# Moving one ScalarE table load ahead of the q normalisation in the steady loop of a decoder layer

**Profiler page.** The page is one execution under the profiler, slowest core; times in us unless marked ns, Lnnn a source line. Parts: engine busy times, 40 slices in busy tenths (PEclk is TensorE's granted clock), DMA queues, the critical chain, the costliest instruction groups (busy, mean ns, idle before and its releaser), DMA issues.

```text
span 1326.6 us, 34598 instructions
## 1 busy us (share of the span) xinstructions
PE 1242.1 (94%) x13319; PEld 796.5 (60%) x13352; DVE 1129.6 (85%) x1960; ACT 800.1 (60%) x1565; POOL 656.8 (50%) x700
## 2 busy tenths in 40 slices
PE   4778999999999999999999999999999999999864
PEld 4655556666656666666566666665666666556421
DVE  7889888888888888888888888888888889889885
ACT  3334567566666766666667666666666665666541
POOL 6767345654544445445444454454444553444332
PEclk9889999999999999999999999999999999999987
DMA  7655332222232222222222222223312222221222
GB/s 244 167 134 139 84 77 52 57 59 56 73 71 72 50 49 59 64 68 72 72 72 48 54 55 64 69 71 72 72 40 54 61 72 64 60 75 35 64 54 52
DMA packets 137331, 97.09 MB, mean 73 GB/s; under 512 B 108112, under 2 KB 110160, under 8 KB 136400
## 3 DMA queue, kind: packets, MB, share of 16 engines
q1 hardware_dynamic: 137168, 94.87, 28.4%
HBM read 37.16 MB, written 8.39 MB: 34 GB/s over the span
## 4 chain that ended last, share of the span: by engine, by line
PE 78%; DVE 7%; issue 4%; POOL 3%; ACT 3%; DMA 3%; SPq 1%; POOLq 0%; ACTq 0%; DVEq 0%
PE bank_b L549 15%; PE bank_a L549 8%; PE bank_y L603 7%; PE bank_y L667 7%; PE bank_a L539 7%; PE rt L618 5%; PE rt L568 4%; PE rt L631 4%; PE bank_o L637 4%; PE bank_b L658 4%; PE bank_a L658 4%; PE bank_o L595 2%; PE bank_y L587 2%; PE bank_y L582 1%; PE bank_o L649 1%
## 5 line engine op out<-in xcount | busy, mean ns | idle before, releaser
L3011 POOL TENSOR_TENSOR gmem<-gmem,unit_g 128x1024 bf16<-128x1024 bf16 x64 | 126.0, 1970 | 245.0 <-DVE unit_g L1512 245.0
L1459 DVE TENSOR_REDUCE negm<-rt 128x16 f32<-128x2048 f32 x64 | 146.3, 2285 | 5.4 <-PE rt L618 2.6
L2433 ACT ACTIVATE pT<-rt 128x2048 f32<-128x2048 f32 x64 | 120.1, 1876 | 26.2 <-PE rt L631 20.4
L549 PE MATMUL bank_a<-mix_r,w_Wr 128*128 128x128 f32 x1024 | 124.5, 281 | 0.9 <-POOL mix_r L2970 0.9
L667 PE MATMUL bank_y<-w2q,gmem 128*128 128x512 bf16 x479 | 113.7, 388 | 12.1 <-DMA gmem<-gmem 9.7
L549 PEld LDWEIGHTS bank_a<-mix_r,w_Wr 128*128 128x128 f32 x1024 | 119.9, 196 | 7.8 <-issue 7.7
L603 PE MATMUL bank_y<-w_Wo,yT 128*128 128x512 f32 x256 | 117.8, 603 | 4.0 <-issue 2.5
L549 PEld LDWEIGHTS bank_b<-mix_k,w_Wk 128*128 128x128 f32 x1024 | 118.5, 193 | 4.4 <-issue 3.5
L549 PE MATMUL bank_b<-mix_k,w_Wk 128*128 128x128 f32 x1024 | 119.8, 275 | 0.7 <-DMA w_Wk<-Wk 0.7
L549 PE MATMUL bank_b<-mix_g,w_Wg 128*128 128x128 f32 x1024 | 120.3, 276 | 0.0
L549 PEld LDWEIGHTS bank_b<-mix_g,w_Wg 128*128 128x128 f32 x1024 | 116.9, 192 | 2.7 <-issue 1.8
(11 more groups left out here) (186 smaller groups left out, 2765.9 us busy)
## 6 DMA issues: line engine op xcount, KB each, us to landing
qx<-qdense SPq DMA_DIRECT2D x64, 224.0 KB, 3.0
context<-ctx SPq DMA_DIRECT2D x32, 384.0 KB, 3.2
gmem<-w SPq DMA_DIRECT2D x16, 512.0 KB, 4.2
xin<-x SPq DMA_DIRECT2D x32, 256.0 KB, 3.4
out<-x SPq DMA_DIRECT2D x32, 256.0 KB, 3.1
vp<-vz SPq DMA_DIRECT2D x32, 128.0 KB, 3.1
odense<-oT SPq DMA_DIRECT2D x128, 32.0 KB, 1.9
pT<-Wv SPq DMA_DIRECT2D x1, 1024.0 KB, 8.5
```

The source lines that it names most:

```text
L549: done = e.matmul(bank[:, m * T:(m + 1) * T], wt[f"W{name}"][:, c, m * P:(m + 1) * P], mix[name][:, c, :], start=(c == 0), stop=(c == KT - 1))
L1459: e.tensor_reduce(negm[:, 0:H].rearrange("p (g a j) -> p g j a", g=4, a=2)[:, :, 2 * i:2 * i + 2, :], rt[:, :].rearrange("p (g j a s) -> p ...
L2433: e.activation(pT[:, :, :].rearrange("p g n -> p (g n)"), rt[:, :], ACT.Exp, scale=float(D) ** -0.5).then_inc(sem(f"act_ex{i}"), 1)
L3011: e.tensor_tensor(blocks(half), blocks(half), per_block(unit[f"g{i}"], 32), ALU.mult).then_inc(sem(f"pool_gsc{i}"), 1)
```

**Starting point.**

| what | value |
|---|---|
| median of three runs | 1328.54 us |
| the profiled execution: its time, its span | 1328.37 us, 1326.6 us |
| PE busy (mean granted clock 0.98) | 1242.1 us, 94% |
| DVE busy | 1129.6 us, 85% |
| ACT busy | 800.1 us, 60% |
| POOL busy | 656.8 us, 50% |
| share of PE in the chain that ended last | 78% |

**Task.**

```python
x = x + attn(_layernorm(x), Wr, Wk, Wv, Wg, Wo, ...)   # r, k, v, g projections; chunked decays;
                                                       # y = (zn * ln_g + ln_b) * silu(g); y @ Wo.T + bo
x = x + xattn(_layernorm(x), ctx, ctx)                 # 32 query heads on 8 key/value heads, softmax
x = x + ffn(_layernorm(x), ln_w, ln_b, W1, b1, W2, b2) # mx_linear, mx_gelu, mx_linear, in bf16
```

**Patch.** The load of the Tanh/GELU set in the loop over n = 9 to 27 (19 rounds) moves three steps up, from behind `x_turned(n)` to ahead of `normalise_q(n)`. The number of loads and all else stay.

```diff
                 normalise_x(n - 2)
                 rstd_log("q", n)
                 rstd_exp("q", n)
+                e.preload_act_table_set(TABLE_GELU)
                 normalise_q(n)
                 queries_x(n - 2)
                 x_turned(n)
-                e.preload_act_table_set(TABLE_GELU)
                 gate_tanh(n - 1)
                 gate_in(n - 1)
                 gelu(n - 4, 2)
```

**Forecast.** TensorE's gapless chain of waits bounds the loop, so its waiting for ScalarE lengthens each round: 15 x 0.4 + 4 x 1.0 = 10 us, trimmed to 9, giving 1337.5 us, range 1332.5 to 1341.5.

**After the run.** The kernel now needs 0.91% more time.

With the load moved the kernel takes 1340.0 us (median of four runs, 1338.84 to 1340.15) against 1328.45 us before, measured beside it: 11.55 us longer, a ratio of 1.0091 with a 95% interval of 1.0079 to 1.0104. That is slower, as forecast, and inside the stated range of 1332.5 to 1341.5 us. The profiled execution has a span of 1336.1 us. Two of the kernels further down had one execution each that took far longer, 2082 and 2486 us, which happened to be the profiled one: their medians and ratios leave it out, and only durations on ScalarE are read from it.

The account below looks back on a forecast made before the run.

Parts of the forecast that it names:

- the old place was free: Behind x_turned the load costs nothing: ScalarE idles another 3.33 us until the gate projection is done; removing it gains nothing.
- the copies behind add nothing: Copies after normalise_q: qdense (about 616.6, ahead of scores at 616.8) and xT keep their order relative to TensorE; nothing added.
- The regular rounds: TensorE's turning of the normalised input starts at about 616.2, 0.4 us later than before, in 15 rounds.
- a few hundredths of a microsecond for the handover: Between normalise_q's new end at about 616.15 and TensorE's turning at about 616.2: a few hundredths.
- The late rounds: Rounds whose input lands late, slack 0.36 us: the load costs about 1.0 us in an estimated four of 19.
- slack that might widen as the rounds grow: Over the loop, part of the slack may widen in longer rounds, taking the sum from 10 to 9 us.
- The way in which it could have been free: At TensorE's turning: something else holds it, or VectorE gains 0.4 us; time stays 1328.5 us; within 0.2% given 0.08.

**Why the prediction was right, and what it mis-sized.**

**The main cause.** TensorE sets the pace of the loop, and the load, moved ahead of the normalisation, makes ScalarE finish the normalised input `xn` 1.28 us later. TensorE transposes (turns) `xn` next. It had 0.97 us between the end of the normalisation and the moment it was free for the turning, of which the handover takes 0.15 us. What exceeds the rest is idle time of TensorE in every round: its wait for `xn` went from 21.0 us in 5 waits to 32.5 us in 24, 19 more waits for the 19 rounds and 11.5 us, and the kernel went from 1328.45 to 1340.0 us.

**That it is the time in the queue, and not the table.** With the load at its old place and six tiny activations (128x1, read by nobody) ahead of the normalisation, which delay it by 1.27 us, the kernel took 1.009 times the time before, as against 1.0091 with the load moved. The normalisation itself takes 0.81 us under either table set. The Trainium skill says so too, in "ScalarE activation tables: per-element evaluation and per-set limits", section "What a function is on this engine": with the same operands an instruction costs the same whichever table is read. The trace agrees, with 0.81 us before and after.

**That the old place was free.** The prediction read it from the 3.33 us that ScalarE idled behind the load until the gate projection was done. Right: with the load gone from there, ScalarE only waits longer at that step, 4.64 us:

```profile
624.11 1.14 ACT L2385 ACTIVATE gt<-bank_b,half_bg 128x128 f32<-128x128 f32 x4 [4.64 <-PE bank_b L549]
```

And with the load one step ahead of its old place, between the copy of the turned queries to `qdense` and the copy of the turned input to `xT`, the kernel took 1.000 (0.999 to 1.001) times the time before. The room for the load ends only at the copy to `qdense`.

**That the copies behind add nothing.** Right for this change, since TensorE does the turning first and the scores, which read `qdense`, behind it: `qdense` ended at 618.54 and its reader started at 618.77. But the copy is not harmless by itself. With the load between the normalisation and the copy to `qdense` the kernel took 1.0102 times the time before, with 13.4 us of waiting for `qdense` (1.4 before) and none added at `xn`.

**The regular rounds.** The prediction had 0.4 us in 15 rounds, with a few hundredths of a microsecond for the handover from ScalarE to TensorE. The handover is 0.15 us (618.06 to 618.21), so the wait is 0.46 us, in 13 rounds. A round grew from 38.04 to 38.55 us, 0.05 us more than the wait: the prediction took the start of the turning from the chain of waits (615.78), while in the timeline it started at 615.71, under the end of the matmuls ahead of it, so from start to start the slack was 0.90 us.

**The late rounds: the mis-sized term.** The prediction took four of them at 1.0 us, and then took a microsecond off the sum of 10 for slack that might widen as the rounds grow. There were six, with 0.59 to 1.29 us and 5.4 us together, and no slack widened: VectorE, whose statistics release the normalisation, is itself paced by TensorE's output projection, for which it waits 0.21 us in nearly every round before and after, and the statistics start 5.07 us behind that step before (607.05 to 612.12) and 5.08 us after (609.01 to 614.09), so the whole chain moves along with TensorE. By these terms the sum is 6.0 + 5.4 = 11.4 us where the prediction had 9; its 1337.5 us was 2.5 us short. The four was a guess from one round. The trace before has seven rounds of the 19 with a slack from start to start of 0.36 to 0.81 us, one of 0.87, and the others at 0.89 or 0.90. Delay and handover less slack, added up over all 19, give 19 x 1.43 - 14.3 = 12.9 us, an estimate; in the profiled executions the loop grew by 12.8 us. Which rounds are late differs between executions, and the two profiled spans differ by only 9.5 us, so that 11.4 us of waiting comes so close to the 11.55 us of the medians is in part luck.

**The way in which it could have been free.** The prediction named VectorE getting ahead of TensorE in the longer round, so that the delay is absorbed. That did not occur, as the 5.07 and 5.08 us show. What is free is only what fits into the slack: two tiny activations ahead of the normalisation cost nothing that can be measured (1.0005, 0.9995 to 1.0015), and four, a delay of 0.79 us, cost 3.2 us where the load's 1.28 us cost 11.5. Above it nothing is absorbed: from six activations to twelve the regular wait grew by 1.40 us for 1.40 us more of delay.

**A longer price of the switch.** The Trainium skill states in "ScalarE: Activation LUTs", section "What ACT_TABLE_LOAD costs", that a switch takes 1283 ns for the load and some 1380 ns of drain, 2.66 us in all. The trace has 1.28 us for the load, and 1.32 us from the end of the copy ahead of it (615.93) to the start of the normalisation (617.25); no drain of that size shows here. By that figure of the Trainium skill the cost would have been about (2.66 - 0.82) x 19 = 35 us, an estimate; the measured 11.5 us decides.

**What to carry to other kernels.**

A step of an engine that is idle 40% of the time still costs if it is put ahead of a result whose reader is near: compare the end of that result with the start of its reader on the engine that sets the pace, take off the handover (0.15 us here), and pay the rest in every round. Count the rounds whose slack is smaller, too: six late ones of 19 made nearly half of the waiting here. In this loop the load is free at both places that were measured behind the last result with a near reader, and costs about 1% one or two steps ahead of them.

**What the runs showed of the hardware.**

- Idle time of TensorE can cost more than itself. With twelve tiny activations ahead of the normalisation TensorE waited 1.81 to 2.51 us in each round (one execution), and in about 11 of the rounds the granted clock then fell to 0.50, the 1.2 GHz level, so that a group of 16 matmuls took 2.09 us instead of 1.15. With waits of 0.46 to 1.29 us in the changed kernel the clock stayed at 1.00. The Trainium skill lists in "TensorE: Matmul & The Clock Gate", section "What's actually happening", just two levels, 1.2 and 2.4 GHz; the trace agrees, with 0.50 and 1.00 in stretches that hold no change. Why the clock fell in one round and not in the next with the same wait (1.85 us at 598.93 with a turning of 1.09 us, 1.85 us at 640.39 with one of 0.63) is left open. The length of the wait alone does not decide it, since behind 2.26 us at 435.97 the clock stayed at 1.00.
- A small activation can begin under the one ahead of it: the first `spare` on 128x1 begins 0.09 us before the end of the copy ahead. Each takes 0.20 us and six of them 1.36 us, with a wait for its own semaphore behind each, so these do not overlap one another. The table load does not overlap the copy ahead: it starts 0.03 us behind its end. Six of the small ones, not four, hold up the next step as long as it does (1.27 and 1.28 us).
